# A four-part attention and state-space block on one core: where the first sequence of the layers is prepared, and how the layer weights are built

## The chip, the cores and the metric

The kernel runs on one core of one Trainium2 chip. The core has five engines that work side by side, each on its own queue in order: PE (TensorE, matmuls), DVE (VectorE), ACT (ScalarE), POOL (GpSimd) and SP (SyncE, which here only issues DMAs). They are ordered against each other by semaphores alone. The metric is the device time of one execution in microseconds (us); lower is better.

## What is computed

All in float32, on 8 sequences of 256 tokens and 128 features, with a context of 64 rows of 96 features per sequence:

```python
# block 0
x = x + attention(layer_norm(x), layer_norm(x))          # 16 heads of 64
x = x + attention(layer_norm(x), context)
x = x + geglu_ff(layer_norm(x))
# block 1: attention over the context again, 16 heads of 8, no norm
x = softmax(q k^T * scale) v Wo + bo + x
# block 2: four state-space layers over context rows and tokens, S = 64 + 256 = 320
h = concatenate([silu(context @ pre_w1) @ pre_w2, x], axis=1)
for l in range(4):
    xi, z = split(rmsnorm(h, norm_w[l]) @ in_proj)        # 256 channels each
    xi    = silu(causal_conv(xi, 4 taps) + conv_b)
    dt, B, C = split(xi @ x_proj);  dt = softplus(dt @ dt_w + dt_b)
    state = exp(dt * A) * state + dt * B * xi             # A = -exp(A_log), 16 states
    h     = h + ((sum(state * C) + xi * D) * silu(z)) @ out_proj
x = rmsnorm(h)[:, 64:]
# block 3: like block 0, with its own weights
```

## The kernel before

Features (or channels) lie on the 128 partitions, tokens along the free axis. Each engine has one program, a list of stages; each stage is a Python function per engine (`cross_tensor`, `cross_scalar`, `cross_vector`, `cross_pool` and so on), which writes out straight-line instructions. What one engine does is in the order of its calls; no scheduler moves anything.

`cross1` is block 1. First PE makes the keys of all 16 heads in banks 0 to 3 (L578), and ACT and DVE copy them out in turn. Then come 8 rounds b, one per sequence: PE makes the values (L595, banks 7 and 6), the transposes of the softmax (L606) for the two halves t of the tokens, the scores of sequence b+2 (L590) and the outputs (L615); DVE takes the maximum, subtracts it, sums (L679, L681, L686) and adds the output to the residual (L707); ACT takes the exponentials (L646) and copies values and transposes out (L259); POOL scales by the reciprocal sum (L718). Its keys, scores, values and transposes lie in `arena`, one large buffer that all stages share.

The layers follow (`mamba_tensor`, `mamba_scalar`, `mamba_vector`, `mamba_pool`). A sequence of a layer has a number g from 0 to 31. It has two parts. Its front is what is needed ahead of the states, in 16 numbered slots n: the norm, `sq`, `ms`, `rs` and `hn` (L1079, L936, L1085 and POOL's L1268), the convolution (L927) with its silu, the gate z (L955), the x-projection (L961), dt (L969), B and C (L977) and the softplus with POOL's L1251 and L1255, DVE's L1188 and POOL's L1259 (dt) and L1262 (u). All matmuls of the front go through bank 7. Its states are 16 steps: PE spreads dt and u to (channel, state) rows (L987, L995), ACT takes exp(dt A) (L1147), DVE multiplies u by B (L1206) and scans (L1211), POOL multiplies two states at a time by C (L1285), PE reduces them (L1030), DVE gates (L1195), and PE projects back.

`mamba_loop` writes the order for every engine: in step n of the states of g the engine also does slot n+3 of the front of g+1, and the last three steps already do slots 0 to 2 of g+2. So a front lies beside the states of the sequence before it. The first front has no such states: it is written out alone, after the two context projections (L920, L922) and what lies between them, and all that waits for the end of `cross1` (`PREV`).

At the end of each layer but the last, `mamba_loop` calls `new_layer`, on POOL `fold`: it builds the weights of the next layer, the convolution's taps times the input projection (L1229, 1024 columns), exp(A) spread for dt (L1234, two of 512) and the D diagonal (L1237, two of 128). `conv_w` exists once, so this stands behind the last convolution of the layer; `rate` and `skip` exist twice. POOL's norm of the next layer's first sequence (L1268) is queued behind it.

SP issues the weight loads of block 3 during blocks 0 and 1, as their buffers come free, then the raw weights of the layers.

## Time and profile before

| | us |
|---|---|
| median of 3 runs (2459.24 to 2459.91) | 2459.28 |
| the profiled execution | 2457.88 |
| its span in the profile | 2456.1 |
| PE busy in the span | 2196.3 (89%) |
| DVE busy | 1942.2 (79%) |
| POOL busy | 1432.6 (58%) |
| ACT busy | 1360.7 (55%) |

The shares are means over stages with different limits: block 0 to 526 us, `cross1` to 641, the layers to about 1930, then block 3. What a change in one stage is worth is read from that stage: which engine has no pauses there, and whose end the next operation waits for. The profile names an operation by its line, what it writes and reads, and how often it came; "idle before" is the pause of its engine ahead of it, with the operation that ended it.

### The profile page before, as it was taken

To read this page: it belongs to the slowest core of one execution; us is meant where nothing else is said; L and a number is where in the kernel's file an instruction comes from. 1 tells how busy PE (TensorE), PEld (TensorE's weight loads), DVE (VectorE), ACT (ScalarE), POOL (GpSimd) and SP (SyncE) were. 2 spreads that over 40 slices of the span, in tenths; PEclk is the share of its full clock that TensorE was granted. 3 is DMA by queue.
4 is the path that set the end of the run, shared out by engine and by line. 5 is a ranking of instruction groups with operands and counts; after the bars stand their busy time and mean duration, and the time that the engine had idled before them with its cause. 6 is when DMAs were issued, how large, how long until landed. Compare 5 with 4: busy or idle time off the path is not lost.

```text
span 2456.1 us, 36069 instructions
## 1 busy us (share of the span) xinstructions
PE 2196.3 (89%) x13420; PEld 1169.4 (48%) x13420; DVE 1942.2 (79%) x2251; ACT 1360.7 (55%) x2972; POOL 1432.6 (58%) x694
## 2 busy tenths in 40 slices
PE   8999989999678888888888888888887899999999
PEld 5666655565333333333333333333333466666457
DVE  5666657648279998999989999899999666666674
ACT  4555543433357666666757667576675355454333
POOL 2333323103268898888989888898988243344130
PEclk9999999999779999999999999999998899999999
DMA  3000020020000000000000000000000000000000
GB/s 126 1 1 1 1 79 1 1 80 1 11 1 1 1 1 7 14 1 1 1 7 14 1 1 1 7 3 1 1 1 1 1 1 1 1 1 1 1 1 18
DMA packets 9402, 24.17 MB, mean 10 GB/s; under 512 B 1360, under 2 KB 5808, under 8 KB 8208
## 3 DMA queue, kind: packets, MB, share of 16 engines
q1 hardware_dynamic: 9232, 21.87, 2.4%
q8 instruction: 110, 1.80, 0.3%
q14 instruction: 60, 0.49, 0.1%
HBM read 20.82 MB, written 1.05 MB: 9 GB/s over the span
## 4 chain that ended last, share of the span: by engine, by line
PE 48%; DVE 30%; issue 18%; ACT 2%; POOL 2%; DMA 0%; DVEq 0%; POOLq 0%; ACTq 0%
DVE ps L1206 13%; DVE arena L1211 8%; PE ps L359 6%; PE ps L342 6%; PE ps L383 5%; PE ps L370 5%; PE ps L615 4%; PE ps L927 3%; PE ps L995 3%; DVE arena L681 2%; PE ps L390 2%; DVE arena L679 2%; PE ps L347 2%; PE ps L578 2%; PE ps L590 2%
## 5 line engine op out<-in xcount | busy, mean ns | idle before, releaser
L1285 POOL TENSOR_TENSOR arena<-arena 128x1280 f32<-128x1280 f32 x256 | 757.5, 2964 | 138.8 <-DVE arena L1211 138.8
L1211 DVE TENSOR_TENSOR_SCAN arena<-arena,ps 128x640 f32<-128x640 f32 x512 | 761.0, 1486 | 17.7
L995 PE MATMUL ps<-arena,rep 32*128 32x320 f32 x2048 | 425.3, 492 | 149.4 <-DVE arena L1211 138.2
L1147 ACT ACTIVATE arena<-ps 128x638 f32<-128x638 f32 x512 | 358.6, 700 | 320.6 <-PE ps L987 309.0
L551 POOL TENSOR_TENSOR arena<-arena 128x1024 f32<-128x1024 f32 x128 | 242.4, 1894 | 425.0 <-DVE arena L486 425.0
L1206 DVE TENSOR_TENSOR ps<-ps,arena 128x640 f32<-128x640 f32 x512 | 415.3, 811 | 29.8 <-PE ps L995 29.1
L987 PE MATMUL ps<-arena,rate 32*128 32x320 f32 x2048 | 426.0, 493 | 4.2 <-POOL arena L1259 4.2
L262 DVE COPY arena<-ps 128x512 f32<-128x512 f32 x448 | 296.5, 684 | 117.6 <-PE ps L383 73.2
L445 ACT ACTIVATE arena<-ps,arena 128x256 f32<-128x256 f32 x512 | 236.0, 473 | 268.7 <-DVE arena L480 268.7
L259 ACT ACTIVATE arena<-ps 128x512 f32<-128x512 f32 (+2 forms) x416 | 222.3, 536 | 276.3 <-PE ps L595 111.0
L995 PEld LDWEIGHTS ps<-arena,rep 32*128 32x128 f32 x2048 | 158.0, 187 | 419.5 <-DVE arena L1211 338.0
L718 POOL TENSOR_TENSOR arena<-arena 128x1024 f32<-128x1024 f32 x48 | 90.3, 1902 | 333.8 <-DVE arena L688 333.8
L480 DVE TENSOR_REDUCE arena<-ps 128x4 f32<-128x1024 f32 x128 | 156.7, 1224 | 105.5 <-PE ps L359 105.5
L927 PE MATMUL ps<-arena,conv_w 128*128 128x320 f32 x512 | 182.4, 481 | 18.0 <-POOL arena L1268 17.4
L1030 PE MATMUL ps<-arena,red 128*32 128x320 f32 x2048 | 194.2, 452 | 2.2 <-POOL arena L1285 2.2
L987 PEld LDWEIGHTS ps<-arena,rate 32*128 32x128 f32 x2048 | 157.0, 187 | 5.1 <-issue 5.1
L359 PE MATMUL ps<-arena 64*128 64x256 f32 x1024 | 146.9, 406 | 8.5 <-ACT arena L259 8.5
L342 PE MATMUL ps<-arena,m 128*128 128x256 f32 x512 | 146.0, 411 | 4.1 <-DVE m L262 4.1
L370 PEld LDWEIGHTS ps<-ident,arena 128*128 128x128 f32 x1024 | 115.2, 141 | 56.8 <-issue 54.7
L927 PEld LDWEIGHTS ps<-arena,conv_w 128*128 128x128 f32 x512 | 91.9, 199 | 104.2 <-issue 62.0
L370 PE MATMUL ps<-ident,arena 128*128 128x128 f32 x1024 | 137.1, 277 | 0.9 <-DVE arena L262 0.9
L383 PE MATMUL ps<-arena 128*64 128x256 f32 x1024 | 124.6, 385 | 7.1 <-issue 5.6
(147 smaller groups left out, 3236.0 us busy)
## 6 DMA issues: line engine op xcount, KB each, us to landing
bq<-in_bq SPq DMA_DIRECT2D x5, 1024.0 KB, 7.2
bo<-in_bo SPq DMA_DIRECT2D x3, 1024.0 KB, 9.7
m<-in_mtaps SPq DMA_DIRECT2D x4, 512.0 KB, 4.6
resid<-in_x SPq DMA_DIRECT2D x4, 256.0 KB, 4.1
wk<-in_wk SPq DMA_DIRECT2D x2, 512.0 KB, 4.4
wv<-in_wv SPq DMA_DIRECT2D x2, 512.0 KB, 7.3
wo<-in_wo SPq DMA_DIRECT2D x2, 512.0 KB, 8.4
wf<-in_wf SPq DMA_DIRECT2D x2, 512.0 KB, 9.1
```

What stands on the lines that cost most here:

```text
L262: return nc.vector.tensor_scalar(o, i, scale, None, ALU.mult) if scale != 1.0 else nc.vector.tensor_copy(o, i)
L342: mm = nc.tensor.matmul(ps[:, bank, i * TOKENS:(i + 1) * TOKENS], m1[:, PAIRS * (h % 2) + h // 2, :], xn[:, nb - first, :], start=True, st ...
L359: mm = nc.tensor.matmul(ps[:, 2 * t + o, i * TOKENS:(i + 1) * TOKENS], kx[rows, 2 * g + 1, t * P:(t + 1) * P], kx[rows, 2 * g, :], start=T ...
L370: mm = nc.tensor.transpose(ps[:, 4 + f, c:c + P], p[:, T % PROBS, 2 * f + i, j * P:(j + 1) * P], ident[:])
L383: mm = nc.tensor.matmul(ps[64 * o:64 * o + 64, 6, g * TOKENS:(g + 1) * TOKENS], v[:, nb % 2, j, h * 64:(h + 1) * 64], pt[:, q % 2, 2 * o + ...
L927: mm = nc.tensor.matmul(ps_front, conv_w[:, k, i * P:(i + 1) * P], B["hn"][:, k:k + SEQ], start=(k == 0), stop=(k == CONV - 1))
L987: mm = nc.tensor.matmul(ps_dt[k], rate[rows, l % 2, i, q * P:(q + 1) * P], B["dt"][rows, p, i, :], start=True, stop=True)
L995: mm = nc.tensor.matmul(ps_u(n, k), rep[rows, q * 8:q * 8 + 8, :].rearrange("p e n -> p (e n)"), B["u"][rows, p, i, :], start=True, stop=True)
L1147: nc.scalar.activation(B["da"][:, n % DEEP, :, 1:SEQ], ps_dt_pair[:, :, 1:SEQ], ACT.Exp).then_inc(s["da"], 1)
L1206: nc.vector.tensor_tensor(ps_dbu(n).rearrange("p (k t) -> p k t", k=2), ps_u_pair(n), B["bsb"][:, p, :].unsqueeze(1).to_broadcast([P, 2, S ...
L1211: nc.vector.tensor_tensor_scan(whole(B["h"], n % HDEEP), whole(B["da"], n % DEEP), ps_dbu(n), 0.0, ALU.mult, ALU.add).then_inc(s["h"], 1)
L1285: nc.gpsimd.tensor_tensor(both, both, B["csb"][:, p:p + 1, :].to_broadcast([P, 4, SEQ]), ALU.mult).then_inc(s["hc"], 2)
```

## The change

Four things are changed, all in the order and the place of work.

The two context projections are made among the keys of `cross1` (`at_key`), in banks 7 and 5. The whole front of sequence 0, and slots 0 to 2 of sequence 1, are laid into the rounds of `cross1`: a table `EARLY` per engine says after which tile (b, t) which slot runs. PE waits before the values of a round until bank 7 has been emptied (`EMPTIED`). POOL builds the first layer's weights ahead of `cross1`.

So that both can be in memory, `cross1` keeps its data beside the front's: the keys lie in the part of `arena` that the states use later, the softmax, values and transposes in the buffers of weights (`bq2`, `bo2`, `wk1`, `bq1`). The loads of block 3's weights are issued after the end of `cross1`, those of its feed-forward after the last convolution.

The weights of the next layer are built in ten pieces of 256 or 128 columns, in slot 6 of the eight sequences of the layer (`fold_ahead`). The convolution's weights of odd layers lie in `wf1`.

```diff
-            B["pe"] = whole(B["h"], 0)[:, 0:BATCH * CTX]
-            B["pl"] = whole(B["h"], 1)[:, 0:BATCH * CTX]
+            B["pe"] = whole(B["ex"])[:, 0:BATCH * CTX]
+            B["pl"] = whole(B["ez"])[:, 0:BATCH * CTX]
...
-                    if left == 2 and new_layer is not None:
-                        new_layer(l + 1)
...
-            for n in range(STATES):
-                front(n, 0, 0, 0, 0)
             start()
-            for n in range(FRONT_LEAD):
-                front(n, 1, 0, 1, 1)
...
+        def conv_weights(l):
+
+            return wf1[:].rearrange("p (k c) -> p k c", k=CONV) if l % 2 else conv_w[:]
...
+            def at_key(h):
+
+                if h == 0:
+                    pe.wait_ge(ld["pre"], 32)
+                    nc.tensor.matmul(ps[:, 7, :], pre1[:], ctxT[:], start=True, stop=True).then_inc(s["pre_full"], 1)
+                if h == 12:
+                    pe.wait_ge(s["pre_t"], 1)
+                    nc.tensor.matmul(ps[:, 5, :], pre2[:], B["pe"], start=True, stop=True).then_inc(s["pre_full"], 1)
+
+            EMPTIED = {2: (s["rs"], 1), 3: (s["cv"], 2), 4: (s["z"], 2), 5: (s["relu"], 1), 6: (s["bev"], 1), 7: (s["rs"], 2)}
...
+            EARLY = {(1, 1): (1,), (2, 0): (3, 4), (2, 1): (5, 6), (3, 0): (7,), (3, 1): (8,), (4, 0): (10,), (4, 1): (11,), (5, 0): (12,), (5, 1): (13,), (6, 0): (14,)}
+
+            def at_tile(b, t):
+                if (b, t) in EARLY or (b, t) == (6, 1):
+                    pe.wait_ge(cross1["v_free"], (b + cross1["seqs"]) * 2 + 1)
+                for n in EARLY.get((b, t), ()):
+                    front(n, 0, 0, 0, 0)
+                if (b, t) == (6, 1):
+                    front(1, 1, 0, 1, 1)
...
+            def fold_ahead(l, b):
+
+                if 1 <= b <= 4:
+                    fold_taps(l, b - 1)
+                if 1 <= b <= 2:
+                    fold_skip(l, b - 1)
+                if b in (0, 5, 6, 7):
+                    k = max(b - 4, 0)
+                    fold_rate(l, k // 2, k % 2)
...
+                        if n == FOLD_SLOT and l + 1 < LAYERS:
+                            fold_ahead(l + 1, g % BATCH)
...
+            EARLY = {(2, 1): ((1, 0),), (4, 1): ((7, 0),), (6, 1): ((11, 0),), (7, 1): ((12, 0), (1, 1), (14, 0))}
...
+            sp.wait_ge(*PREV)
+            for dst, n in ((wk1, "wk1_3"), (bq1, "bq1_3"), (wv1, "wv1_3"), (wo1, "wo1_3")):
+                sp.dma_start(dst[:], ins[n]).then_inc(ld["self3"], 16)
+            for dst, n in ((wk2, "wk2_3"), (bq2, "bq2_3"), (wv2, "wv2_3"), (bo2, "bo2_3")):
+                sp.dma_start(dst[:], ins[n]).then_inc(ld["cross3"], 16)
```

PE in a round of `cross1` (b = 2), before: values, then per half the transposes and the next scores, then the outputs.

```order
L595 MATMUL ps<-vo,ctxT 64x512 x4
L606 MATMUL ps<-ident,arena 128x128 x8
L590 MATMUL ps<-arena,resid 128x512 x2
L606 MATMUL ps<-ident,arena 128x128 x8
L590 MATMUL ps<-arena,resid 128x512 x2
L615 MATMUL ps<-arena 128x256 x8
```

The same round now, L944 being the convolution of the first sequence (before L927).

```order
L612 MATMUL ps<-vo,ctxT 64x512 x4
L623 MATMUL ps<-ident,bq 128x128 x8
L607 MATMUL ps<-arena,resid 128x512 x2
L944 MATMUL ps<-arena,conv_w 128x320 x4
L623 MATMUL ps<-ident,bq 128x128 x8
L607 MATMUL ps<-arena,resid 128x512 x2
L944 MATMUL ps<-arena,conv_w 128x320 x4
L632 MATMUL ps<-bq,wk 128x256 x8
```

Four convolution matmuls stand behind each pair of scores, ahead of the transposes and of the outputs.

PE from the last outputs of `cross1` to the first burst of states (L987 and L995 spread dt and u), before.

```order
L615 MATMUL ps<-arena 128x256 x8
L920 MATMUL ps<-ctxT,pre 128x512
L922 MATMUL ps<-arena,pre 128x512
L936 MATMUL ps<-arena,mean_w 128x320
L927 MATMUL ps<-arena,conv_w 128x320 x8
L955 MATMUL ps<-arena,w_z 128x320 x2
L961 MATMUL ps<-arena,w_x 96x320 x2
L969 MATMUL ps<-arena,w_x 128x320 x2
L977 MATMUL ps<-arena,pick 128x320 x2
L987 MATMUL ps<-arena,rate 128x320 x2
L936 MATMUL ps<-arena,mean_w 128x320
L995 MATMUL ps<-arena,rep 128x320 x2
```

The same place now, from the last outputs (L632) to the first convolution of sequence 1.

```order
L632 MATMUL ps<-bq,wk 128x256 x8
L1004 MATMUL ps<-arena,rate 128x320 x2
L1012 MATMUL ps<-arena,rep 128x320 x2
L1004 MATMUL ps<-arena,rate 128x320 x2
L944 MATMUL ps<-arena,conv_w 128x320 x2
```

Between the outputs and the first spread of dt nothing is left.

POOL at the end of a layer, before: the products with C (L1285), dt and u, then the build of the next layer's weights, then the norm (L1268).

```order
L1285 TENSOR_TENSOR arena<-arena 128x1280
L1259 TENSOR_TENSOR arena<-arena 128x640
L1262 TENSOR_TENSOR arena<-arena 128x640
L1229 TENSOR_TENSOR conv_w<-m 128x1024
L1234 TENSOR_TENSOR rate<-rep,nega 128x512 x2
L1237 TENSOR_TENSOR skip<-ident,mvec 128x128 x2
L1268 TENSOR_TENSOR arena<-arena 128x320
```

POOL in the second sequence of the first layer now; L1368 is the product with C, L1302 and L1307 are pieces for the next layer, L1334 and L1338 the sums before dt.

```order
L1368 TENSOR_TENSOR arena<-arena 128x1280
L1302 TENSOR_TENSOR wf<-m 128x256
L1307 TENSOR_TENSOR skip<-ident,mvec 128x128
L1368 TENSOR_TENSOR arena<-arena 128x1280
L1334 TENSOR_TENSOR arena<-arena 128x640
L1368 TENSOR_TENSOR arena<-arena 128x1280
L1338 TENSOR_TENSOR arena<-arena 128x640
L1368 TENSOR_TENSOR arena<-arena 128x1280
```

The build has left the layer's end; one or two of its pieces stand between the third and fourth product of each sequence.

## Rows read from the trace of the kernel before

**Rows 1.** Busy us by stretch: PE, PEld, DVE, ACT, POOL; then PEclk, DMA share.
```profile
541.00:641.00 100.00, 91.83 (x385) 54.66 (x386) 73.63 (x89) 34.46 (x48) 30.56 (x18) 0.98 0.01 4
641.00:687.00 46.00, 25.02 (x52) 10.06 (x50) 3.14 (x8) 19.52 (x38) 14.08 (x12) 0.61 0.04 14
797.00:948.00 151.00, 131.56 (x952) 53.49 (x944) 148.59 (x141) 104.27 (x185) 134.79 (x61) 1.00 0.01 4
```

**Rows 2.** Timeline, a round of `cross1`: start, us, engine, line, operation, [idle before].
```profile
585.00 0.48 DVE L707 SCALAR_TENSOR_TENSOR resid<-ps,small,resid 128x256 f32<-128x256 f32 x1 [2.16 <-PE ps L615]
...
592.74 3.62 PE L615 MATMUL ps<-arena 128*128 128x256 f32 x16
...
596.39 0.48 DVE L707 SCALAR_TENSOR_TENSOR resid<-ps,small,resid 128x256 f32<-128x256 f32 x1 [2.15 <-PE ps L615]
```

**Rows 3.** Timeline, last outputs of `cross1`, first spread of dt, first states.
```profile
636.28 3.69 PE L615 MATMUL ps<-arena 128*128 128x256 f32 x16 [0.78 <-ACT arena L259]
...
681.88 1.44 PE L987 MATMUL ps<-arena,rate 32*128 32x320 f32 x4 [4.21 <-POOL arena L1259]
683.35 0.70 ACT L1147 ACTIVATE arena<-ps 128x638 f32<-128x638 f32 x1 [4.34 <-PE ps L987]
...
685.83 0.90 PE L995 MATMUL ps<-arena,rep 32*128 32x320 f32 x2
...
687.39 0.83 DVE L1206 TENSOR_TENSOR ps<-ps,arena 128x640 f32<-128x640 f32 x1 [7.33 <-PE ps L995]
```

**Rows 4.** Timeline of DVE: L1188, one per sequence, and one first step.
```profile
717.45 3.41 DVE L1188 SCALAR_TENSOR_TENSOR arena<-arena 128x640 f32<-128x640 f32 x1 [0.44 <-POOL arena L1255]
...
797.75 0.83 DVE L1188 SCALAR_TENSOR_TENSOR arena<-arena 128x640 f32<-128x640 f32 x1
...
920.34 0.81 DVE L1206 TENSOR_TENSOR ps<-ps,arena 128x640 f32<-128x640 f32 x1
...
948.22 0.83 DVE L1188 SCALAR_TENSOR_TENSOR arena<-arena 128x640 f32<-128x640 f32 x1
...
991.79 3.53 DVE L1188 SCALAR_TENSOR_TENSOR arena<-arena 128x640 f32<-128x640 f32 x1 [0.18 <-issue]
...
1034.95 0.80 DVE L1188 SCALAR_TENSOR_TENSOR arena<-arena 128x640 f32<-128x640 f32 x1
...
1875.74 0.82 DVE L1188 SCALAR_TENSOR_TENSOR arena<-arena 128x640 f32<-128x640 f32 x1
```

**Rows 5.** Timeline of POOL and PE at the first layer's end.
```profile
954.94 2.35 POOL L1229 TENSOR_TENSOR conv_w<-m 128x1024 f32<-128x1024 f32 x1
957.24 2.48 POOL L1234 TENSOR_TENSOR rate<-rep,nega 128x512 f32<-128x512 f32 x2
959.68 0.76 POOL L1237 TENSOR_TENSOR skip<-ident,mvec 128x128 f32<-128x128 f32 x2
960.76 0.86 POOL L1268 TENSOR_TENSOR arena<-arena 128x320 f32<-128x320 f32 x1 [0.32 <-POOL skip L1237]
...
961.67 2.50 PE L927 MATMUL ps<-arena,conv_w 128*128 128x320 f32 x4 [4.96 <-POOL arena L1268]
```

**Rows 6.** Timeline of PE: the keys in a stream, and one lone matmul.
```profile
527.00 13.90 PE L578 MATMUL ps<-ctxT,m 96*128 96x512 f32 x32
...
937.58 0.81 PE L969 MATMUL ps<-arena,w_x 128*128 128x320 f32 x2
```

**Rows 7.** Timeline of POOL: its first operation in `cross1`.
```profile
550.08 3.76 POOL L718 TENSOR_TENSOR arena<-arena 128x1024 f32<-128x1024 f32 x2 [87.66 <-DVE arena L688]
```

**Rows 8.** Timeline of POOL in a steady sequence, the fourth product with C onward.
```profile
938.93 2.91 POOL L1285 TENSOR_TENSOR arena<-arena 128x1280 f32<-128x1280 f32 x1 [0.60 <-DVE arena L1211]
942.18 1.56 POOL L1251 TENSOR_TENSOR arena<-arena 128x640 f32<-128x640 f32 x1 [0.34 <-ACT arena L1126]
...
946.55 1.56 POOL L1255 TENSOR_TENSOR arena<-arena 128x640 f32<-128x640 f32 x1
948.31 3.49 POOL L1285 TENSOR_TENSOR arena<-arena 128x1280 f32<-128x1280 f32 x1 [0.19 <-DVE arena L1211]
```

More of the change, by code:

```diff
@@ L569, in cross_buffers, with nothing, cross_tensor @@
             return B
-        def cross_tensor(pe, s, before, source):
-            B = cross_buffers()
+        def nothing(*place):
+            pass
+        def cross_tensor(pe, s, before, source, at_key=nothing, at_values=nothing, at_tile=nothing):
+            B = cross_buffers(s)
             pe.wait_ge(s["foldm_a"], s["folds"] + UNITS // 2)
@@ L873, in slot_of, with mamba_loop @@
             return resid[:, bass.ds(b, 1), :].rearrange("p a t -> p (a t)")
-        def mamba_loop(eng, front, states, start, new_layer=None):
+        def mamba_loop(states, start):
             def turn(l, b, parity, left):
@@ L1077, in front @@
                 if n == 0:
-                    act.wait_ge(s["resid"], g + 1)
+                    if g < BATCH:
+                        act.wait_ge(s["pre_done"], 3)
+                        act.wait_ge(cross1["resid"], cross1["seqs"] + slot + 2)
+                    else:
+                        act.wait_ge(s["resid"], g + 1)
                     nc.scalar.activation(B["sq"], slot_of(slot), ACT.Square).then_inc(s["sq"], 1)
@@ new lines, in mamba_scalar, with at_tile, rates_scalar @@
+            EARLY = {(1, 0): (0,), (1, 1): (1,), (2, 0): (4,), (2, 1): (6,), (3, 0): (7,), (3, 1): (8, 9), (4, 0): (10,), (4, 1): (11,), (5, 0): (12,), (5, 1): (13,), (6, 0): (14,),
+                     (6, 1): (15,)}
+            def at_tile(b, t):
+                for n in EARLY.get((b, t), ()):
+                    front(n, 0, 0, 0, 0)
+                if b == 6:
+                    front(t, 1, 0, 1, 1)
+            return at_key, at_tile, lambda: mamba_loop(states, lambda: decay(0, 0))
+        def rates_scalar(act):
+            act.wait_ge(ld["mvec"], 16)
+            nc.scalar.activation(nega[:], mvec[:].rearrange("p (l c) -> p l c", c=V_COLS)[:, :, V_ALOG:V_ALOG + 2 * STATES], ACT.Exp).then_inc(s["nega0"], 1)
@@ L1413, in _ @@
             cross_pool(pool, cross0)
-            cross_pool(pool, cross1)
-            mamba_pool(pool)
+            setup, at_tile, layers = mamba_pool(pool)
+            setup()
+            cross_pool(pool, cross1, at_tile)
+            layers()
             self_pool(pool, self3, ph["ln31"])
@@ L1432, in _ @@
             act.preload_act_table_set("natural_log_exp_and_others")
-            cross_scalar(act, cross1)
-            mamba_scalar(act)
+            at_key, at_tile, layers = mamba_scalar(act)
+            cross_scalar(act, cross1, at_key, at_tile)
+            layers()
             self_fold_copy(act, act_copy, self3, 0, self3["fold_free"])
@@ L1455, in _ @@
             ln_fold_vector(dve, ph["ln03"], "g03", "b03", cross1, 8 ** -0.5)
+            rates_vector(dve)
             ff_vector(dve, ff0, "bf01", "bf02")
-            cross_vector(dve, cross1, "bo1")
-            mamba_vector(dve)
+            at_key, at_tile, layers = mamba_vector(dve)
+            cross_vector(dve, cross1, "bo1", at_key, at_tile)
+            layers()
             self_fold_copy(dve, dve_copy, self3, 1, self3["fold_done"])
@@ L1482, in _ @@
             ff_tensor(pe, ff0, ph["ln03"], (ld["ff0"], 32), cross1)
-            cross_tensor(pe, cross1, resid_done(ff0), tokens)
             pe.wait_ge(const["spread"], 1)
-            mamba_tensor(pe)
+            at_key, at_values, at_tile, layers = mamba_tensor(pe)
+            cross_tensor(pe, cross1, resid_done(ff0), tokens, at_key, at_values, at_tile)
+            layers()
             self_fold_tensor(pe, ph["self3"], (1, 2))
```

214 lines of the change are left out of this document (123 added, 91 removed).

## The prediction

> **What bounds the kernel now.** I read first the busy time by stage [rows 1]. In the cross-attention with context of the second block (`cross1`, 541 to 641 us) PE is busy 91.8 of 100 us. In the stretch after it (641 to 687) nobody is busy: PE 25 of 46, DVE 3.1, and the granted clock is 0.61, between TensorE's two levels of 1.2 and 2.4 GHz. In the steady part of the layers (797 to 948) DVE is busy 148.6 of 151, so there DVE is the bound. The change touches all three places.
>
> Then the timeline of each. One round of `cross1` lasts from one residual addition on DVE to the next, 596.39 - 585.00 = 11.39 us, and ends with PE's output matmuls (3.62 us), for which DVE waits 2.15 us [rows 2]. So what is added to PE there lengthens the round, and what is added to ACT (34 of 100 us busy), POOL (31) or DVE (74) has room.
>
> The stretch after it is a chain: the last output matmuls end at 636.28 + 3.69 = 639.97, the first multiplication of the state loop (L1206) starts at 687.39 [rows 3]. Between the two lie 47.4 us in which the two context projections and the whole preparation ("front") of the first sequence run one operation after the other.
>
> Last, the layers. The DVE operation L1188 comes once per sequence, so its starts show the step. From 797.75 to 948.22 there are four steps of 37.62 us. From 797.75 to 1875.74 there are 28, in 1077.99 us, where 28 x 37.62 = 1053.4: 24.6 us too many. The first layer's end alone (948.22 to 1034.95, two steps) holds 86.73 - 75.24 = 11.5 of them [rows 4]. At that end POOL builds the next layer's weights in one go from 954.94 to its normalization at 960.76, and PE stands 4.96 us before the convolution that needs it [rows 5].
>
> **The change part by part.**
>
> *Context projections and first front move into `cross1`.* Removed is the chain of 47.4 us. What stays behind `cross1` is: the first spread of dt (2 matmuls, 1.44 us at the half clock), one exponential (0.70), the first burst up to L1206 (687.39 - 685.83 = 1.56) and handovers of 0.1 [rows 3]: 3.8 us; with PE's parts halved at the full clock 2.3. I take 3.1, the middle, since PE has just been busy but waits for ACT in between. Saved: 44.3 us.
>
> Added to PE in `cross1`: 2 projections of 512 columns at 13.90/16 = 0.87 [rows 6], 1.7 us in the key phase, where PE is the bound too. Then for the first sequence 1 mean, 8 convolution, 2 gate, 2 x-projection, 2 dt and 1 B matmul in rounds 1 to 5, 16 of 320 columns. The lower end is 0.87 x 320/512 = 0.54 each, the upper a lone one with its drain, 0.81 [rows 6]: 8.7 to 13.0. I take 0.6, 9.6 us, because half of them come in fours and the stream goes on behind them. The C matmul and the mean of sequence 1 fall into round 6, where no scores are left and PE waits for DVE: 0 to 2 x 0.81, I take 0.3. Sum +11.6 (10.4 to 16.3).
>
> The waits that come along hide, by their place. PE is queued in order, so a wait in `cross1` holds back the transposes, scores and outputs behind it, and with them DVE. But every value that PE waits for was started half a round or a round (5 to 11 us) earlier: the normalization by POOL is behind the softmax scaling of the round before; the eviction of the shared bank 7 is one or two ACT operations of 0.4 to 0.7 us. ACT, which waits for PE in the same way, delays only copies that the outputs need some 3 us later. POOL gets four or five operations in pauses. If that cover is gone, it is rival 2.
>
> *Setup and DMAs.* POOL's first build (about 7 us) moves into its idle 87.66 us ahead of `cross1` [rows 7]: nothing. The rates (one small operation on ACT, one on DVE) move ahead of the feed-forward: at most 0.5, I take 0. On SP the weights of the last block are now queued behind the end of `cross1`, ahead of the second layer's raw weights. Those are wanted by POOL only in the second sequence, a step (37.6 us) later; the block's own weights only when the layers end. Nothing waits: 0. They land while the layers start, and the DMA share of the steady part was 0.01 [rows 1].
>
> *First sequences.* Before, L1206 to the first L1188 took 717.45 - 687.39 = 30.06, in a steady sequence 948.22 - 920.34 = 27.88; the next two steps took 80.30 instead of 75.24 [rows 4]. The 2.2 us come from the half clock at the start, and I give back 2.0. The 5.1 us come from the L1188 at 717.45 that took 3.41 us instead of 0.83. In the first sequence no gate of a sequence before it holds DVE back, so DVE is early, waits 0.44 for POOL and then loses to POOL's next operation. That stays: 0 (bounds 0 to 5.1).
>
> *Weights in pieces.* The seam's POOL block (2.35 + 2.48 + 0.76, then a wait of 0.32 [rows 5]) goes, PE's pause with it, and the slow clock and lost L1188 that follow. I take 24 of 24.6 us, as a part may not be the seams' (bounds 11.5, the one seam I read, and 24.6). Added are ten pieces per layer in slot 6 of eight sequences. A piece of 256 columns costs between 0.38 (128) and 1.24 (512) [rows 5], linearly 0.67. In a steady sequence POOL idles there 0.60 before the multiplication by C and 0.34 before the next sum [rows 8]: 0.94. A single piece fits. Two sequences of each layer get two pieces, 0.67 + 0.38 = 1.05, less some 0.05 by which neighbours on POOL overlap: up to 0.1 late. So the last difference before L1188 (L1255) ends between 0 and 0.1 later. L1188 starts at 948.22, 0.11 behind that end (946.55 + 1.56), and POOL's large multiplication 0.09 later (948.31) [rows 4, 8]. So it just holds: 0.
>
> The row shows what is at stake: whoever starts first keeps the other out, POOL's multiplication took 3.49 instead of 2.91 behind L1188 [rows 8], and at 717.45 and 991.79 L1188 took 3.41 and 3.53 behind POOL [rows 4]. The Trainium skill (SBUF — State Buffer, "Who interferes with whom") speaks against the change here: a VectorE instruction with two SBUF inputs and a GpSimd instruction that reads SBUF exclude each other for a whole instruction, by issue order. L1188 is the one operation of the state loop with both inputs in the arena, and the trace agrees, since L1206, with one input in PSUM, keeps its 0.8 us beside POOL. By that rule any lateness over 0.09 us costs the full price of rival 1, below; by the mean row it costs nothing.
>
> **Sum.** 44.3 - 11.6 + 2.0 + 24.0 = 58.7 us. The profiled execution took 2457.9 (span 2456.1), so 2399.2; the median of the runs is 1.4 above it: 2400.6, and I say 2400. Its own range, from the ends of the terms: 45.1 - 10.4 + 7.1 + 24.6 = 66.4 gives 2393; 43.6 - 16.3 + 0 + 24 = 51.3 gives 2408.
>
> **Rivals.**
> 1. *The double pieces make L1188 lose.* One loss costs 1034.95 - 991.79 - 37.62 = 5.5 us, the stall and the slow clock behind PE's pause [rows 4]. The sequence after a loss did not lose again (1034.95 took 0.80), so of six double pieces three would lose: 16.6 us, 2417; if all six, 33 us, 2434. For it: 0.09 us is little. Against: the linear price just fits.
> 2. *PE's waits in `cross1` do not hide.* From 639.97 to the spread of dt at 681.88 the chain took 41.9 us; less PE's own 11.6, some 30 are latency. Half of it exposed: +15, 2415; all: 2431. Against: the distance of half a round.
> 3. *The change doesn't do what it says at the seams*: they stay because another hand-over between layers ends last there. +24: 2424. Against: PE's 4.96 us are put down to POOL's normalization.
> 4. *Slower.* Single pieces also push POOL over, and L1188 loses in every second of the 31 steps, or in all 24 sequences with a piece: 12 x 5.5 = 66 us, 2467, or 132 us, 2533. It decides from 11 losses on (58.7/5.5), and a single piece would have to cost over 0.94 + 0.09 = 1.03 us, not far below the 1.24 of 512 columns.
>
> **How the numbers follow.** Forecast 0.62 (2393 to 2408), rival 1 0.22, rival 2 0.07, rival 3 0.04, rival 4 0.04, the rest unknown. From 2390 to 2428 holds the forecast, rival 1 with three or four losses, half of rival 2, and rival 3: over 8 in 10. A measurement of this kernel tells about 0.2% (4.9 us) from no change; every case but rival 4 is faster by more: faster 0.94, same 0.02, slower 0.04.
>
> **What would show it.** Right: L1206's first start near 655 us; `cross1` some 11 us longer, its PE without waits for ACT or POOL of over 1 us; no DVE wait of 5 us at a layer's end; steps of 37.6 us across it; one L1188 of 3.4 us, in the first sequence. Rival 1: L1188 over 3 us in second or third sequences of a layer. Rival 2: PE waits on evictions or the normalization inside `cross1`. The prediction is wrong if the rounds of `cross1` grow by more than the added matmuls, or if the steps change where no seam is.

## The result and the profile after

The changed kernel takes 2402.73 us (median of four runs, 2400.77 to 2410.82), the kernel before 2459.59 us beside it: a ratio of 0.9775, 95% interval 0.9753 to 0.9797. The profiled execution took 2402.89 us with a span of 2401.2, against 2457.88 and 2456.1 before: 54.9 us less of span. The time forecast was 2400. Some of its terms did not come out as forecast; they are taken up below, behind the runs that sort them.

Three stretches answer to [rows 1]. Columns of the busy time by stretch: the stretch and its length, busy us of PE, PEld, DVE, ACT and POOL with instructions, then PEclk, DMA share and GB/s. Kernel after:

```profile
541.00:649.00 108.00, 101.05 (x428) 60.27 (x426) 77.10 (x95) 51.02 (x83) 39.38 (x23) 1.00 0.00 1
649.00:651.00 2.00, 1.37 (x10) 0.83 (x11) 0.42 (x1) 0.95 (x2) 0.00 (x0) 1.00 0.71 225
794.00:945.00 151.00, 131.36 (x952) 53.52 (x948) 148.54 (x141) 104.04 (x185) 137.17 (x65) 1.00 0.01 3
```

`cross1` has become 8 us longer. PE, ACT and POOL have more to do in it, and the clock is full throughout. Of the idle stretch of 46 us some 2 us are left. The steady part has the same 148.5 us of DVE in 151; POOL has 2.4 us more, the pieces.

The timeline of DVE, the residual addition that ends each round of `cross1`, answers to [rows 2]. Columns of a timeline: start, us, engine, line, operation, and in brackets the idle time before it with what ended it. Kernel after:

```profile
564.00 0.48 DVE L730 SCALAR_TENSOR_TENSOR resid<-ps,small,resid 128x256 f32<-128x256 f32 x1 [2.16 <-PE ps L632]
...
575.93 0.48 DVE L730 SCALAR_TENSOR_TENSOR resid<-ps,small,resid 128x256 f32<-128x256 f32 x1 [2.69 <-PE ps L632]
...
591.24 0.48 DVE L730 SCALAR_TENSOR_TENSOR resid<-ps,small,resid 128x256 f32<-128x256 f32 x1 [4.20 <-PE ps L632]
...
603.31 0.48 DVE L730 SCALAR_TENSOR_TENSOR resid<-ps,small,resid 128x256 f32<-128x256 f32 x1 [2.63 <-PE ps L632]
...
615.92 0.48 DVE L730 SCALAR_TENSOR_TENSOR resid<-ps,small,resid 128x256 f32<-128x256 f32 x1 [2.56 <-PE ps L632]
...
628.00 0.48 DVE L730 SCALAR_TENSOR_TENSOR resid<-ps,small,resid 128x256 f32<-128x256 f32 x1 [2.23 <-PE ps L632]
...
639.17 0.48 DVE L730 SCALAR_TENSOR_TENSOR resid<-ps,small,resid 128x256 f32<-128x256 f32 x1 [1.39 <-PE ps L632]
...
648.04 0.48 DVE L730 SCALAR_TENSOR_TENSOR resid<-ps,small,resid 128x256 f32<-128x256 f32 x1 [3.48 <-PE ps L632]
```

Before, the eight stood at 562.22, 573.61, 585.00, 596.39, 607.78, 619.18, 631.15 and 640.01. The first comes 1.78 us later (the two projections). Then the rounds grow by 0.54 (one matmul added), 3.92 (eight), 0.68 (two), 1.22 (three) and 0.69 us (two). The seventh is 0.80 us shorter, because before its output matmuls (L615) took 5.38 us at a granted clock of 0.76 (624 to 631 us) and now (L632) 3.69 at 1.00; the eighth is the same. In all `cross1` ends 8.03 us later. The longest wait of PE in it that was not there before is 1.8 us for a front operation of ACT, in the seventh round; before, PE waited 1.9 us for DVE in that round.

The stretch behind `cross1` answers to [rows 3]. Timeline of the kernel after:

```profile
644.31 3.69 PE L632 MATMUL ps<-bq,wk 128*128 128x256 f32 x16 [0.78 <-ACT bq L264]
...
647.93 0.81 PE L1004 MATMUL ps<-arena,rate 32*128 32x320 f32 x4
...
648.78 0.70 ACT L1183 ACTIVATE arena<-ps 128x638 f32<-128x638 f32 x1 [4.62 <-PE ps L1004]
...
650.58 0.83 DVE L1255 TENSOR_TENSOR ps<-ps,arena 128x640 f32<-128x640 f32 x1 [2.04 <-PE ps L1012]
```

From the end of the last outputs (644.31 + 3.69 = 648.00) to the first multiplication of the state loop there are 2.58 us instead of 47.4. The loop starts at 650.58 instead of 687.39, 36.8 us earlier.

The layers answer to [rows 4]. L1237 is what L1188 was. Timeline of DVE, kernel after:

```profile
678.47 3.42 DVE L1237 SCALAR_TENSOR_TENSOR arena<-arena 128x640 f32<-128x640 f32 x1 [0.44 <-POOL arena L1338]
...
945.31 3.32 DVE L1237 SCALAR_TENSOR_TENSOR arena<-arena 128x640 f32<-128x640 f32 x1 [0.39 <-POOL arena L1338]
...
985.70 0.82 DVE L1237 SCALAR_TENSOR_TENSOR arena<-arena 128x640 f32<-128x640 f32 x1
...
1249.02 0.83 DVE L1237 SCALAR_TENSOR_TENSOR arena<-arena 128x640 f32<-128x640 f32 x1
...
1550.16 3.43 DVE L1237 SCALAR_TENSOR_TENSOR arena<-arena 128x640 f32<-128x640 f32 x1 [0.33 <-POOL arena L1338]
...
1592.96 0.80 DVE L1237 SCALAR_TENSOR_TENSOR arena<-arena 128x640 f32<-128x640 f32 x1
...
1818.58 0.83 DVE L1237 SCALAR_TENSOR_TENSOR arena<-arena 128x640 f32<-128x640 f32 x1
```

The thirty steps from 678.47 to 1818.58 take 1140.11 us, 11.5 more than 30 x 37.62 = 1128.6. Before, the thirty from 717.45 on took 1158.29. What DVE waits for in the layers shows where this came from. Rows of the waits by engine and line: us in total, times, longest. First the kernel before (718 to 1876), then the kernel after (680 to 1820):

```profile
DVE ps L1206 <- PE ps L995: 19.7, 9, 5.6
```

```profile
DVE ps L1255 <- PE ps L1012: 2.2, 4, 1.0
DVE arena L1237 <- POOL arena L1338: 1.2, 3, 0.4
```

The waits for PE at the seams are gone, and the step across the second layer's end (to 1249.02) is 37.6 us. Left are three long L1237: the one of the first sequence (678.47), which was there before, and two others, the ninth of all (945.31) and the twenty-fifth (1550.16). They belong to the first sequences of the second and the fourth layer, so they stand where two of the three seams were, and at these two layer ends the steps are still longer than 37.62 us (37.96 and 40.39, 37.89 and 42.80). Neither stands beside two pieces, which is what the prediction feared.

So the span divides into -36.8 (start of the state loop), -2.2 (from there to the first L1237, 27.89 instead of 30.06), -18.2 (thirty steps) and +2.3 (from the last L1237 to the end): -54.9.

### The profile page after: what moved, and what is told of

Same layout as the page of the kernel before. It is cut to its first block, busy times and chain, and to the rows that moved or that the text cites. A ratio compares the mean times of both kernels' runs of the same rounds, so it can differ in the third digit from the quotient of the medians.

```text
span 2401.2 us, 36107 instructions
## 1 busy us (share of the span) xinstructions
PE 2173.5 (91%) x13420; PEld 1162.4 (48%) x13420; DVE 1944.3 (81%) x2251; ACT 1358.1 (57%) x2972; POOL 1434.0 (60%) x714
## 3 DMA queue, kind: packets, MB, share of 16 engines
HBM read 20.82 MB, written 1.05 MB: 9 GB/s over the span
## 4 chain that ended last, share of the span: by engine, by line
PE 48%; DVE 30%; issue 18%; ACT 2%; POOL 1%; DMA 0%; DVEq 0%; POOLq 0%
DVE ps L1255 14%; DVE arena L1260 8%; PE ps L347 6%; PE ps L364 6%; PE ps L388 5%; PE ps L375 5%; PE ps L632 4%; PE ps L1012 3%; PE ps L944 2%; PE ps L395 2%; PE ps L352 2%; PE ps L607 2%; DVE arena L701 2%; PE ps L595 2%; DVE arena L703 2%
## 5 line engine op out<-in xcount | busy, mean ns | idle before, releaser
L1368 POOL TENSOR_TENSOR arena<-arena 128x1280 f32<-128x1280 f32 x256 | 757.5, 2964 | 119.5 <-DVE arena L1260 119.5
L556 POOL TENSOR_TENSOR arena<-arena 128x1024 f32<-128x1024 f32 x128 | 242.3, 1893 | 426.9 <-DVE arena L491 426.9
L1004 PE MATMUL ps<-arena,rate 32*128 32x320 f32 x2048 | 420.8, 487 | 0.0
L267 DVE COPY arena<-ps 128x512 f32<-128x512 f32 x432 | 285.8, 685 | 116.8 <-PE ps L388 73.2
L264 ACT ACTIVATE arena<-ps 128x512 f32<-128x512 f32 (+2 forms) x384 | 203.1, 530 | 224.2 <-PE ps L612 72.9
L741 POOL TENSOR_TENSOR arena<-arena 128x1024 f32<-128x1024 f32 x32 | 60.2, 1901 | 195.5 <-DVE arena L710 195.5
L375 PEld LDWEIGHTS ps<-ident,arena 128*128 128x128 f32 x1024 | 115.5, 141 | 56.8 <-issue 54.9
L347 PEld LDWEIGHTS ps<-arena,m 128*128 128x128 f32 x512 | 90.4, 195 | 52.2 <-issue 44.1
L364 PEld LDWEIGHTS ps<-arena 64*128 64x128 f32 x1024 | 89.1, 188 | 42.5 <-issue 26.5
```

What stands on the lines that cost most here:

```text
L267: return nc.vector.tensor_scalar(o, i, scale, None, ALU.mult) if scale != 1.0 else nc.vector.tensor_copy(o, i)
L347: mm = nc.tensor.matmul(ps[:, bank, i * TOKENS:(i + 1) * TOKENS], m1[:, PAIRS * (h % 2) + h // 2, :], xn[:, nb - first, :], start=True, st ...
L364: mm = nc.tensor.matmul(ps[:, 2 * t + o, i * TOKENS:(i + 1) * TOKENS], kx[rows, 2 * g + 1, t * P:(t + 1) * P], kx[rows, 2 * g, :], start=T ...
L375: mm = nc.tensor.transpose(ps[:, 4 + f, c:c + P], p[:, T % PROBS, 2 * f + i, j * P:(j + 1) * P], ident[:])
L556: nc.gpsimd.tensor_tensor(p[:, r, :, :], p[:, r, :, :], rinv[:, r, :].unsqueeze(2).to_broadcast([P, 4, TOKENS]), ALU.mult).then_inc(s["sca ...
L1004: mm = nc.tensor.matmul(ps_dt[k], rate[rows, l % 2, i, q * P:(q + 1) * P], B["dt"][rows, p, i, :], start=True, stop=True)
```

## The experiments

The theory: the serial stretch and the seams each give their own part. What is left over in the layers is a contest behind scan 11 of a sequence, where L1237 on DVE and POOL's product with C (L1368) are both free to start and keep each other out. The rivals: the parts do not add up; the pieces are simply too much work for POOL; or the long L1237 are harmless and the long steps have another cause. The thirty steps of each kernel are measured on its profiled execution, from the L1237 of the first sequence on.

**e0 and e14, the changed kernel again.** No edit, on two further occasions.

> The changed kernel unaltered, beside the others on one chip, for the spread of its runs and to see what in its trace comes back. Theory (the long step at the end of sequence 7 has a cause in the program): DVE again stands about 0.4 us before the ninth L1237 (945.31 in the first trace) and that L1237 takes over 3 us, and the step of the first sequences is again 40.8. Rival (pure chance decides which sequence loses): other sequences lose. Time 2400 to 2411 as before.

> The changed kernel unaltered, on the same chip as the three others of this call, for comparison: 2402, between 2399 and 2411 as it was on two others, with the long L1237 at the ninth place.

Measured: 2402.32 (2398.68 to 2403.15, ratio 0.9767, 0.9753 to 0.978) and 2399.17 (2398.26 to 2407.23, ratio 0.9763, 0.9747 to 0.978). Thirty steps: 1139.73 and 1136.32. The ninth L1237 is long both times (3.30 and 3.32 us); the twenty-fifth only in e0. So the ninth is not chance. Of the twenty-fifth e14 tells less, since two steps of 38.4 us at a lower granted clock lie on it there (below).

**e2 and e3, one part alone.** The core of the first (pieces undone in the changed kernel):

```
-    if n == FOLD_SLOT and l + 1 < LAYERS:
-        fold_ahead(l + 1, g % BATCH)
+    if left == 2 and new_layer is not None:      # in mamba_loop, on POOL
+        new_layer(l + 1)                         # all six builds in one go
```

e3 is the reverse: the kernel before with `fold_ahead`, two sets of convolution weights, and the load of the last block's feed-forward weights moved to the end.

> The changed kernel with the pieces undone: one set of convolution weights, and POOL builds the next layer's weights in one go at the layer's end, as before. Theory (the two parts add): the serial stretch and the start give 36.8 + 2.2, the first sequence's two steps 1.9, the end costs 2.3, the seams are back: 2459.6 - 38.6 = 2421, with a DVE step of some 43 us and a PE pause of 5 us at each of three seams. Rival (the seams' cost came from the late weights loads of the last block or from the start, and pieces do nothing): 2403.

> The kernel before with the pieces alone: weights of the next layer built in slot 6 of its sequences, odd layers in the idle feed-forward weights, whose own load moves to the end; the first sequence is still prepared behind the cross-attention. Theory (the two parts add): between all of the 24.6 us of excess from 797.75 on and what the changed kernel got of them, 16.3 (two new losses of 8.3): 2435 to 2443, no step over 42 us at a layer's end but where L1188 loses. Rival (at the seam something else ends last, too): 2455 to 2460.

Measured: 2419.55 (2418.2 to 2431.5, ratio 0.9849, 0.9827 to 0.9872) and 2444.2 (2439.63 to 2444.61, ratio 0.9931, 0.9916 to 0.9946); the kernel before took 2459.89 beside them. So the front alone gives 40.3 us, the pieces alone 15.7, together 56.0; the whole change gave 56.9. The parts add, though e3 lies 1 us above the 2435 to 2443 expected of it. In e2 the seams are back (step 43.41 to the first row, 41.59 to the second); timeline of DVE, L1239 there:

```profile
951.21 3.53 DVE L1239 SCALAR_TENSOR_TENSOR arena<-arena 128x640 f32<-128x640 f32 x1 [0.18 <-issue]
...
992.80 0.80 DVE L1239 SCALAR_TENSOR_TENSOR arena<-arena 128x640 f32<-128x640 f32 x1
```

In e3 there are no seams, but the ninth L1193 is long again (987.11, 3.30 us), and so is the twenty-fifth.

**e4, no pieces at all.** The layers after the first use the first layer's weights:

```
-    if n == FOLD_SLOT and l + 1 < LAYERS:
-        fold_ahead(l + 1, g % BATCH)
```

> The changed kernel without any weight build for the later layers: they compute with the first layer's convolution weights, rates and skip matrices (that part of the computation is left out). Theory A (a tie: after scan 11 DVE's L1237 and POOL's product are both free to start, 0.1 us apart, and chance decides, with or without a piece before it): some sequences still lose, runs between 2394 and 2403 and not agreeing. Theory B (the pieces make POOL late and only that makes L1237 lose): one loss, in the first sequence, 2402.7 - 8.3 = 2394.4, and the runs agree within 1 us.

Measured: 2398.48 (2396.58 to 2400.18, ratio 0.975, 0.9735 to 0.9765). Timeline of DVE, e4:

```profile
944.79 3.33 DVE L1237 SCALAR_TENSOR_TENSOR arena<-arena 128x640 f32<-128x640 f32 x1 [0.38 <-issue]
```

Theory B falls: the ninth is long without any piece, and DVE stood 0.38 us for nothing that the profile shows. Theory A's chance falls with e0, since it is always the ninth. The thirty steps take 1136.17 us, as in e14 (1136.32). In the two other profiles of the changed kernel they take 3.6 to 3.9 us more, and there the twenty-fifth is long. That is not the price of the piece beside it. In the changed kernel POOL is late before it comes to the piece: one of its products starts 0.28 us later than a step of 37.61 us behind the one in the sequence before, though the scan of DVE ahead of it is on time. Timeline of POOL, kernel after:

```profile
1493.62 2.91 POOL L1368 TENSOR_TENSOR arena<-arena 128x1280 f32<-128x1280 f32 x1 [1.57 <-DVE arena L1260]
...
1531.51 2.91 POOL L1368 TENSOR_TENSOR arena<-arena 128x1280 f32<-128x1280 f32 x1 [1.85 <-DVE arena L1260]
```

The lateness passes through the front to POOL's last difference L1338, which ends at 1550.06, and the next product starts at 1550.02, ahead of L1237. In e2, which has no pieces, POOL is late by the same 0.28 us at the twenty-first sequence, and its L1239 is long (1412.29, 3.43 us). So with at most two pieces, in slot 6, the pieces cost the steps nothing that these runs can tell.

**e11, the same work at another place of the instruction streams.** A theory formed on these rows: the delay belongs to a place in the program, not to the work.

```
     dve.wait_ge(s["nega0"], 1)
+    for r in range(20):
+        dve.sem_inc(s["shift"], 1)
...
     pool.wait_ge(s["nega"], 1)
+    for r in range(20):
+        pool.sem_inc(s["shift"], 1)
```

> The changed kernel with 20 instructions more on DVE and on POOL (increments of a semaphore that nobody reads, placed ahead of the feed-forward and in POOL's setup, where both idle). What they compute and wait for stays. Theory (the 0.4 us at the ninth L1237 and the 0.25 us on POOL at the twenty-fifth belong to a place in the engines' instruction streams, since they stood at the same place in five kernels and the trace shows instruction loads near them): they leave these places, both L1237 take 0.8 us there, and unless they come down on another tie the kernel takes 2402.7 - 8.3 = 2394. Rival (they belong to the work, such as the end of a layer): both stay, 2402.

Measured: 2397.87 (2396.93 to 2403.96, ratio 0.9756, 0.9741 to 0.9772), with e0 at 2402.32 on the same chip. Timeline of DVE, e11 (L1239 there):

```profile
945.67 0.83 DVE L1239 SCALAR_TENSOR_TENSOR arena<-arena 128x640 f32<-128x640 f32 x1
...
983.28 0.83 DVE L1239 SCALAR_TENSOR_TENSOR arena<-arena 128x640 f32<-128x640 f32 x1
...
1021.27 3.30 DVE L1239 SCALAR_TENSOR_TENSOR arena<-arena 128x640 f32<-128x640 f32 x1 [0.42 <-POOL arena L1340]
```

The ninth is short now. The eleventh has the same wait (0.42), the same length (3.30) and the same steps around it (37.99 and 40.39, as 37.96 and 40.39 in the changed kernel). The twenty-fifth is short too, which tells nothing here: as in e14, two steps of 38.4 us lie on it. So 20 instructions that compute nothing move the event by two sequences: it is tied to the place in the streams, and the rival (the end of a layer) falls. Both engines were moved at once, so this run does not tell their parts apart.

**e1, the order behind scan 11 fixed.** One wait on POOL:

```
     pool.wait_ge(s["h"], g * STATES + (n + DEEP + 1))
+    if n == 11 and ahead is not None:
+        pool.wait_ge(s["s2"], ahead[0] + 1)
     nc.gpsimd.tensor_tensor(both, both, ...)      # the product with C
```

> The changed kernel with one wait more on POOL: its large product with C after scan 11 starts only when DVE's L1237 (the one operation of the state loop with both inputs in the arena) has ended. Theory (what is left in the layers is a contest of two operations that keep each other out, and whoever starts first decides): L1237 takes 0.8 us in every sequence, the three of 3.3 to 3.4 us (first sequence, 945.31, 1550.16) are gone, and with them the 11.5 us by which the 30 steps from 678.47 to 1818.58 exceed 30 x 37.62. The product starts 0.75 us later but takes 2.90 instead of 3.48, so it ends 0.2 later, which POOL's later pauses take up: 2402.7 - 11.5 = 2391, and the runs agree within 1 to 2 us. Rival 1 (POOL is what ends last in a sequence): 31 x 0.2 = 6 us come back, 2397. Rival 2 (a long L1237 costs nothing, the long steps have another cause): 2403, with long steps that remain while L1237 takes 0.8.

Measured: 2400.37 (2392.97 to 2400.77, ratio 0.9751, 0.9738 to 0.9765). Timeline of DVE, e1:

```profile
683.43 0.83 DVE L1237 SCALAR_TENSOR_TENSOR arena<-arena 128x640 f32<-128x640 f32 x1 [0.45 <-POOL arena L1338]
...
723.73 0.83 DVE L1237 SCALAR_TENSOR_TENSOR arena<-arena 128x640 f32<-128x640 f32 x1
...
949.85 0.83 DVE L1237 SCALAR_TENSOR_TENSOR arena<-arena 128x640 f32<-128x640 f32 x1 [0.41 <-POOL arena L1338]
```

And POOL around the third of these rows:

```profile
947.85 1.55 POOL L1338 TENSOR_TENSOR arena<-arena 128x640 f32<-128x640 f32 x1
950.85 2.90 POOL L1370 TENSOR_TENSOR arena<-arena 128x1280 f32<-128x1280 f32 x1 [1.45 <-DVE arena L1237]
```

Every L1237 takes 0.8 us. The expected time was 2391, and it missed: the thirty steps shrink by 6.5 us (to 1133.62), not by 11.5. The first step stays at 40.30, without a long L1237, so its excess there is no lost contest: the granted clock is 0.70 from 683 to 700 us, and DVE waits three times for PE (1.02, 0.48 and 0.38 us). Two steps around 1138.76 are 0.8 us too long each, with L1237 at 0.8, and DVE still stands 0.4 us before the ninth (step 37.98) and 0.3 before the twenty-fifth (step 37.90). That last row answers a question: at 949.85 POOL's difference had ended at 949.40 and nothing of POOL's was running, so the delay is DVE's own and the contest only makes it dear (3.1 instead of 0.36 us). The other 5 us of e1's profiled run were lost before the layers: 3.0 of them in one fall of the clock (below), the rest was not traced. Rival 1, a later end on POOL, is not seen: the other steps are 37.60 to 37.65.

**e5 and e13, twice the pieces, without and with that order.**

```
     def fold_ahead(l, b):
+        if b in (0, 3, 4, 5, 6, 7):  # the sequences with a single piece
+            once_more(...)           # rep times nega, 256 columns into an idle tile
         if 1 <= b <= 4:
```

> The changed kernel with a second piece of 256 columns (its result is not used) in the 18 sequences that have one, in the same slot: 1.44 us instead of 0.73, where POOL has some 1.0 to spare. Theory (what decides is who is first after scan 11: as soon as POOL's last difference L1338 comes more than 0.1 us later, POOL's product follows it at once and L1237 loses): L1237 takes over 3 us in nearly all of the 18, each costs 3.1 (the stall) to 5.5 (with a slow clock after it): 2402 + 56 to 99, 2458 to 2501. Rival (lateness of 0.4 us only delays L1237 by as much): 18 x 0.4 = 7, 2410.

> The kernel with doubled pieces in slot 6 (14 long L1237 and 2446) with the one wait of e1 added: POOL's product after scan 11 starts only when L1237 has ended. The pieces and POOL's lateness stay. Theory (the 44 us of the doubled pieces are the lost contest, not POOL's lateness): all L1237 take 0.8 us, each of the 18 sequences is at most 0.4 us longer (L1237 still waits that long for POOL's difference): 2394 + 18 x 0.4 = 2401, up to 2406. Rival (POOL's work itself is too much, 1.44 us where 1.0 is free, and the wait makes it later still): steps stay over 40 us, 2440 or more.

Measured: e5 2446.31 (2444.66 to 2450.38, ratio 0.9951, 0.9935 to 0.9968), 44.0 above e0 on the same chip and below the 2458 to 2501 expected; e13 2402.2 (2399.76 to 2402.55, ratio 0.9762, 0.9747 to 0.9777). Timelines of e5, POOL and then DVE:

```profile
784.04 0.75 POOL L1308 TENSOR_TENSOR wf<-rep,nega 128x256 f32<-128x256 f32 x1
784.73 0.75 POOL L1302 TENSOR_TENSOR wf<-m 128x256 f32<-128x256 f32 x1
...
792.65 1.56 POOL L1347 TENSOR_TENSOR arena<-arena 128x640 f32<-128x640 f32 x1
794.16 2.90 POOL L1377 TENSOR_TENSOR arena<-arena 128x1280 f32<-128x1280 f32 x1
```

```profile
794.31 3.43 DVE L1237 SCALAR_TENSOR_TENSOR arena<-arena 128x640 f32<-128x640 f32 x1 [0.39 <-POOL arena L1347]
...
835.13 3.42 DVE L1237 SCALAR_TENSOR_TENSOR arena<-arena 128x640 f32<-128x640 f32 x1 [0.36 <-POOL arena L1347]
```

The same sequences in e13, timeline of DVE:

```profile
793.92 0.82 DVE L1237 SCALAR_TENSOR_TENSOR arena<-arena 128x640 f32<-128x640 f32 x1 [0.40 <-POOL arena L1347]
...
831.87 0.83 DVE L1237 SCALAR_TENSOR_TENSOR arena<-arena 128x640 f32<-128x640 f32 x1 [0.38 <-POOL arena L1347]
```

In e5 POOL's product follows its difference without a pause (792.65 + 1.56 = 794.21, start 794.16). L1237, free 0.1 us later, ends 0.68 us behind the product's end (797.74 against 797.06), so nearly all of its 0.8 us of work comes after it. Besides the first sequence, 14 of the other 17 with doubled pieces lose so (the ninth, long in e0 as well, among them); the three that don't are all in the third layer, each right behind a loss and a step of 41.5 to 43.1 us in which the granted clock was 0.66 to 0.78 for 15 us. In a row of losses a step takes 40.83 us, 3.2 more than 37.62: the lower end of the 3.1 to 5.5 expected. With the one wait POOL is exactly as late, L1237 waits the same 0.4 us, and the step is 37.96. So of the 44 us nearly all are the contest and not POOL's work. The Trainium skill (SBUF — State Buffer, "Who interferes with whom") calls this an exclusive lock by issue order between a VectorE instruction with two SBUF inputs and a GpSimd instruction that reads SBUF; these two kernels agree with it on both sides, the product taking 3.48 us behind L1237 and 2.90 otherwise.

**e6, the doubled pieces where POOL has room.**

```
-FOLD_SLOT = 6
+FOLD_SLOT = 2
```

> The doubled pieces of e5, the same work on POOL, but in slot 2, where POOL idles 1.57 us ahead of its product instead of some 1.0 in slot 6. Theory (a piece costs nothing where it fits, and L1237 loses only where POOL's difference before it comes late): L1237 takes 0.8 us in the sequences with doubled pieces, 2394 to 2403. Rival (POOL's total work in a sequence is what counts, whatever the slot): 14 long L1237 as in e5, 2446.

Measured: 2397.89 (2394.8 to 2403.69, ratio 0.9753, 0.9735 to 0.9771), thirty steps 1136.20, long L1237 only in the first sequence and at the ninth. Timeline of POOL, e6, around slot 2:

```profile
774.30 0.74 POOL L1308 TENSOR_TENSOR wf<-rep,nega 128x256 f32<-128x256 f32 x1
774.99 0.73 POOL L1302 TENSOR_TENSOR wf<-m 128x256 f32<-128x256 f32 x1
775.92 2.91 POOL L1377 TENSOR_TENSOR arena<-arena 128x1280 f32<-128x1280 f32 x1 [0.20 <-DVE arena L1260]
```

The product still waits 0.20 us for DVE: 1.4 us of pieces fit. The rival (POOL's total work) falls.

**e7, eight matmuls more in the third round of `cross1`.**

```
+    for r in range(more):             # 4 for the first sequence, in each half
+        nc.tensor.matmul(ps_front, conv_weights(l)[:, 0, ...], B["hn"][:, 0:SEQ], start=True, stop=True)
     for k in taps:
```

> The changed kernel with the first convolution matmul of the first sequence run five times instead of once in each half (results overwritten): 8 matmuls of 320 columns more on PE, all in the third round of the cross-attention with context. Theory (PE bounds that round, and a matmul costs what its columns take, 0.54 us, with no drain): the round grows by 8 x 0.54 = 4.3 us, from 15.31 to 19.6, the others not at all. The prediction's price, 0.6, gives 4.8, its upper end, 0.81, gives 6.5. Rival (the round still has room, 0.4 us as the others had): 3.9.

Measured: 2411.47 (two runs, 2408.81 and 2414.12; ratio 0.9806, 0.9786 to 0.9827). Timeline of DVE, e7:

```profile
580.91 0.48 DVE L730 SCALAR_TENSOR_TENSOR resid<-ps,small,resid 128x256 f32<-128x256 f32 x1 [2.69 <-PE ps L632]
...
600.53 0.48 DVE L730 SCALAR_TENSOR_TENSOR resid<-ps,small,resid 128x256 f32<-128x256 f32 x1 [6.36 <-PE ps L632]
...
612.60 0.48 DVE L730 SCALAR_TENSOR_TENSOR resid<-ps,small,resid 128x256 f32<-128x256 f32 x1 [2.63 <-PE ps L632]
```

The round takes 19.62 us instead of 15.31, 4.31 / 8 = 0.54 each, with no room left in it, and the next takes 12.07 as before. PE bounds the round, at 0.54 per matmul. The rest of the 9 us lies elsewhere in that profile (its rounds already start 5 us later).

**e9, the version that the runs point to:** the order of e1 and slot 2.

> The changed kernel with the wait of e1 and with the pieces in slot 2: the version that the runs point to. Theory: no long L1237; the 30 steps after the first L1237 take at most 1133.6 us as in e1 (1140 in the changed kernel), and the 0.28 us on POOL at the twenty-fifth is covered too: 2395 (2392 to 2400, by how often the clock is slow elsewhere). Rival (slot 2 delays POOL's products after scans 3 and 5, for which PE waits): steps of more than 37.7 us in the sequences with pieces, 2400 or more.

Measured: 2397.36 (2391.79 to 2400.56, ratio 0.9739, 0.9723 to 0.9754), with e14 at 2399.17 on the same chip. No long L1237; thirty steps 1133.34 against 1136.32 in e14. The fastest run of all is among its five, but its interval overlaps that of the changed kernel: it beats the kernel before, and whether it beats the changed one by the 3 us that its steps show, these runs do not settle.

## Why the prediction came out as it did

- **Start of the state loop: 32.7 forecast (44.3 - 11.6), 36.8 measured.** The mechanism held: the added waits of PE in `cross1` hide, and rival 2 fell. One of them is 1.8 us, where the prediction named over 1 us as a sign against it, but it costs the round nothing. Two terms were mis-sized. *Added to PE in `cross1`* was +11.6 (10.4 to 16.3) and measured +8.03, below its lower end. The price was chosen as 0.6 and is 0.54 (e7), and four rounds took up some 0.4 us each that the prediction gave them no credit for: two matmuls cost 0.68 and 0.69, three 1.22, eight 3.92, each about 0.40 under 0.54 apiece. That room lies in the second half of a round. From its transposes to the end of its scores PE takes 2.99 us in the kernel before (578.36 to 581.35), and 2.59 when matmuls of the front stand ahead of it (582.84 to 585.43). In the second round the one added matmul stands behind it: it keeps 2.99 (568.75 to 571.74), and the round grows by the whole 0.54. What PE waits for there the profile does not name. For the seventh round 0.3 was forecast, and it became 0.8 shorter, by the clock: no step of the prediction, and so luck. The tail was taken as 3.1, between the half and the full clock, and took 2.58 at the full clock.
- **First sequences: 2.0 forecast, 2.2 measured** (27.89 us to the first L1237, as in a steady sequence, so nothing waited for the loads of the last block). The long L1237 stays, as said, but its price was read wrongly: 5.1 us of the next two steps were put down to it, and 1.9 of them went (80.30 to 78.45), where 0 was forecast. The kernel before has DVE wait 1.02, 0.48 and 0.38 us for PE behind its long L1188, and e1, whose first L1237 is short, has the same three waits and a first step 2.7 us over 37.62.
- **Seams: 24.0 forecast.** The thirty steps gave 18.2, of which 1.9 in the two steps of the first sequence: 16.3, within the bounds of 11.5 to 24.6 but a third below the choice. The seams did go (e2 against the changed kernel: thirty steps of 1159.76 and 1140.11). The step that failed is "I take 24 of 24.6", which made everything over 37.62 a cost of the seams. The long L1188 at 991.79 was counted as part of the first seam. It is the ninth, and the ninth is long without a seam (the changed kernel, e3) and without a piece (e4): it costs 40.39 + 37.96 - 75.24 = 3.1 us. At the other two seams of the kernel before L1188 takes 0.80 us (1304.81 and 1612.45), so a seam by itself does not make it long. Another, at 1550.16, costs 42.80 + 37.89 - 75.24 = 5.4, and was new. So the signs "steps of 37.6 us across it" and "one L1188 of 3.4 us" were met at one layer's end of three, and by one L1237 of three.
- **Pieces: 0 forecast, and right at the double pieces**, where the prediction saw the risk: no L1237 is long there in any of the three profiles of the changed kernel. The piece of 256 columns, taken as 0.67 us, took 0.73 to 0.75. Rival 1's price of 5.5 us was too high for most losses: a loss alone is 3.1 to 3.2, and 5.4 only where a slow clock follows (granted 0.81 from 1560 to 1575 us, 1.00 from 955 to 970). Rival 4 was right in its mechanism and its direction: at 1.44 us (e5) 14 sequences lose, and at two pieces, some 1.05, none does. Where between the two it turns, and so the 1.03 us that the prediction named, no run shows.
- **A term that was missing:** from the last L1237 to the end the kernel takes 2.3 us more (582.6 instead of 580.4). It goes with the granted clock: 30 to 40 us behind that L1237 it is 0.69, against 0.94 in the kernel before, and 90 to 100 us behind it 0.66 against 0.83. In e6, where it is 0.96 and 0.83 at these places, the stretch takes 580.1 us. Why it fell is not shown.

So 2400 was as near as it was by luck, because two misses had opposite signs: 4.1 us better up to the start of the state loop (36.8 against 32.7), 7.9 us worse behind it (18.2 + 2.2 - 2.3 = 18.1 against 24.0 + 2.0). The range was also drawn too narrow: its slow end took 24 us for the seams and not the lower bound of 11.5 that the prediction had read; with it the end would be 2420.5 instead of 2408.

## What to carry to other kernels

Where two engines may touch the same memory at nearly the same moment and keep each other out, read who starts first and by how much; here 0.1 us decided over 3.2, and one wait that fixes the order removed 44 us in the kernel with doubled pieces, though little in the kernel as changed. Put filler work where the engine's idle time is, and look behind it, not only at it: the same work cost nothing in slot 2 and 44 us in slot 6. Before a stall is charged to the structure that stands beside it, ask whether it also occurs without that structure.

## What the hardware showed that was not expected

**A delay tied to a place in the instruction streams.** DVE stood about 0.4 us before the ninth L1237 in every kernel here but the one before and e2, where the seam lies on it, and e11, where 20 instructions more moved it to the eleventh. The trace has a queue of instruction loads, and in the changed kernel one lands 0.7 us after the start at 945.31, between 946.00 and 946.25; in e0, e9 and e11 one follows at 0.5 to 0.9 us as well (944.25 after 943.58, 950.50 after 949.87, 1021.75 after 1021.27). Rows of the DMA view of the changed kernel from 944.5 to 946.5 us (queue and kind, packets, MB, share of 16 engines):

```profile
q14 instruction: 1, 0.01, 1.5%
```

POOL's late product at 1531.51 is the same sort of event on another engine: a load of that queue follows it too, between 1532.00 and 1532.25. In e9 one comes between 1045.00 and 1045.25, behind a product that starts 0.29 us late (1044.36); there DVE stands 0.33 us before the twelfth L1237. That the load and the delay have one cause is only argued from this. Other loads of that queue come without any long step; why, stays open.

**The clock falls for the same work, or does not.** In the seventh round of the first block's cross-attention both kernels run the same instructions. In both PE waits 0.77 us ahead of the second transposes and then 1.88 us ahead of the output matmuls. Timeline of PE and busy time of a stretch inside these matmuls, first the changed kernel, then e1:

```profile
457.30 3.69 PE L632 MATMUL ps<-arena 128*128 128x256 f32 x16 [1.88 <-DVE arena L267]
...
458.00:460.00 2.00, 2.00 (x11) 1.74 (x10) 1.91 (x4) 0.00 (x0) 1.31 (x1) 1.00 0.00 0
```

```profile
457.99 6.66 PE L632 MATMUL ps<-arena 128*128 128x256 f32 x16 [1.88 <-DVE arena L267]
...
458.00:460.00 2.00, 2.00 (x5) 1.64 (x6) 1.97 (x3) 0.38 (x1) 0.62 (x1) 0.50 0.00 0
```

The same waits stand ahead, and the granted clock is 1.00 (the level of 2.4 GHz) in one and 0.50 (1.2 GHz) in the other, where the matmuls take 2.97 us more. e1 comes to this place 0.68 us later and leaves it 3.65 us later. In the layers of several profiles two steps in a row are 38.40 and 38.38 us, at no fixed place, with the clock at 0.91 (e0, 1398 to 1418 us). The runs of one kernel here lie up to 13 us apart (e2), and where they lie far apart the slower one has the lower mean granted clock: in e2 2418.20 us at 0.982 and 2431.50 at 0.975, in e9 2391.79 at 0.989 and 2400.56 at 0.986. These runs do not show what sets it.
